# Four transformer layers on eight cores: new order tables, outputs copied out in halves, an MLP layer in four pieces, three evictions on another engine

## The chip, the cores and the metric

The kernel runs on all 8 cores of one Trainium2 chip. Each core works alone on its own inputs; nothing is exchanged between cores. The metric is the device time in microseconds of the slowest core, as a median of several executions. Before the change it is 301.3 us (three runs: 301.14, 301.30 and 301.69).

## The reference, cut to what matters

Input `x` is (2, 512, 128) in fp32, with a condition vector (2, 128) and a context of 77 tokens (2, 77, 128). Four layers follow one another; all have 16 heads of 8 dimensions:

- Layer 0: adaptive layer norm, self-attention over all 512 tokens, cross-attention to the context, MLP 128 -> 512 -> 128 with GELU.
- Layer 1: self-attention in shifted windows of 64 tokens, cross-attention that keeps the 16 largest scores of 77, SwiGLU MLP.
- Layer 2: adaptive layer norm, self-attention over 512 tokens with rotary embedding and an input mask, cross-attention, then `h = gelu(xm @ mlp_W1 + mlp_b1); x = x + g_mlp * (h @ mlp_W2 + mlp_b2)`.
- Layer 3: `out = softmax(q k) v; x = x_q + (out @ Wp + bp)`, cross-attention only.

Each core returns 128 of the 1024 tokens. Layers 0 and 1 are worked out by each core for all 512 tokens of its sequence, since the self-attention of layer 2 needs them as keys; from there on only the core's own 128 tokens are queries.

## The kernel before, in words

Seven stages are numbered 0 to 6: `SELF0, CROSS0, WINDOW, TOPK16, SELF2, CROSS2, CROSS3`. In stages 0 to 3 the 512 tokens are split into four streams of 128 tokens, `b = 0..3`, which are interleaved with each other. From stage 4 (SELF2) only stream 0 is left, so a unit `(s, b)` of the last three stages, (4, 0), (5, 0) and (6, 0), has no other unit beside it and its steps follow one another.

The work is cut into pieces, named tuples such as `("hT", (5, 0), 0)`. For a unit of the last stages they are, in order:

- `ln`, `lnx`: mean and variance on VectorE, the power -0.5 on GpSimd (L767), the normalised tile `xhat` on VectorE (L1077).
- `hT`: TensorE transposes `xhat` into a PSUM bank (L1306), ScalarE takes it out with scale and bias (L923).
- `q`: one fp32 matmul (L1406), taken out by ScalarE (L940 without bias in stage 5, L942 with bias in stage 6).
- `tk`: scores of some heads into a bank (L1430 or L1459), VectorE finds the extreme (L1228), ScalarE exponentiates (L966, result `PQ`).
- `ex`: TensorE transposes the exponentials back into a bank (L1306), ScalarE (L869) or VectorE (L1124) copies them out as `PT`.
- `pv`: one group of four heads is multiplied by the values into a bank named `outputs` (L1608, L1618), groups g = 0 to 3, each 128 columns wide here.
- `save`: ScalarE copies the whole `outputs` bank, 512 columns, into `OG` (L880).
- `oT`: four transposes of `OG`, one a group (L1306); VectorE divides by the sums (L1257, L1258); `onT` transposes again (ScalarE copies, L971); `proj` multiplies (L1491) and VectorE adds into `X` (L1266).
- After stage 5 the MLP: `ln`, `lnx`, `hT` again, then `ha`: the inner layer, 128 -> 512, as four matmuls into one bank (L1498) and four GELUs on ScalarE (L979), then `down` (L1512) and the addition into `X`.

Each fp32 matmul of the last stages shows as two matmul instructions in the profile.

What is run in which order is fixed by tables. `TAKEN` holds for TensorE, VectorE, ScalarE and GpSimd a string of letters; each letter takes the next piece of one of 18 queues. `BANK_DIGITS` says which of six PSUM banks each piece uses, and `FILL_DIGITS` how many columns of bf16 matmuls without use (units of 128 columns, L1322, function `keep_warm`) TensorE runs ahead of a piece; they are issued after the wait for a free bank and before the wait for the piece's operands. The two other banks are the `outputs`, taken in turn by the units. ScalarE needs another activation table for Exp, Gelu and Silu. A load (L851) is written directly behind the last piece that used the table before, wherever the next user stands (`NEXT_TABLE`). Waits are on counters: each piece waits for the piece whose operand it reads and for the reader of its bank's last content.

ScalarE's order at the end of stage 5 is: `tk 3`, table load for Gelu, `ex 3`, `save`, `onT`, `hT`, `ha`, table load for Exp.

## Time and profile before

| what | value |
|---|---|
| median of the runs | 301.3 us |
| profiled execution, its own time | 302.17 us |
| its span, slowest core (core 0) | 300.3 us |
| spans of the eight cores | 293.9 to 300.3 us |
| TensorE busy (core 0) | 270.8 us, 90% |
| VectorE / ScalarE / GpSimd busy | 212.8 / 200.5 / 89.6 us |
| mean granted TensorE clock of the cores | 0.937 to 0.965 |

The profile is one execution. Its span is that of the slowest core, from its first to its last instruction; the rest of the execution's time lies around it. Busy shares are averages over stages of different kinds. The granted clock is given as a share of the full 2.4 GHz, so 0.50 is the lower level of 1.2 GHz.

### The profile page before, as it was taken

What the parts mean: (1) busy time and instruction counts of PE and PEld (TensorE: products, weight loads), DVE (VectorE), ACT (ScalarE), POOL (GpSimd) and SP (SyncE); (2) the same over time, 40 slices, a digit from 0 to 9 for tenths busy, and PEclk for the clock granted to TensorE, in tenths of its full rate; (3) what the DMA queues carried; (4) which work ended last, traced back from release to release, by engine and by line L of the source; (5) the groups of instructions that cost most, each with busy time, mean ns of one, the idle gap of its engine ahead of it and who ended that gap; (6) DMA issues with size and microseconds to landing.
All of it is one profiled execution on the core that took longest, in us unless ns stands there. A gap on an engine that the chain in (4) does not pass through costs nothing.

```text
span 300.3 us, 8142 instructions; the slowest of 8 cores (293.9 to 300.3 us)
## 1 busy us (share of the span) xinstructions
PE 270.8 (90%) x2929; PEld 186.6 (62%) x2929; DVE 212.8 (71%) x862; ACT 200.5 (67%) x558; POOL 89.6 (30%) x140
## 2 busy tenths in 40 slices
PE   7789999999999999999998999677889999778775
PEld 3258476666767776877776877265579767534432
DVE  4868869998771464575899897999989899143231
ACT  4463486689999987685968785597645386435453
POOL 4100119720220551032367454746651000000110
PEclk9998799999999997885999899959999999999999
DMA  6889300000000000000000000000000000000000
GB/s 127 234 274 337 152 2 3 2 4 3 0 8 3 0 2 2 1 4 0 3 0 4 2 2 3 0 2 2 0 3 0 2 2 0 4 0 2 0 1 11
DMA packets 3032, 9.05 MB, mean 30 GB/s; under 512 B 739, under 2 KB 1968, under 8 KB 2608
## 3 DMA queue, kind: packets, MB, share of 16 engines
q1 hardware_dynamic: 2760, 8.48, 9.4%
q8 instruction: 24, 0.39, 0.6%
q14 instruction: 16, 0.13, 0.2%
q10 hardware_dynamic: 232, 0.05, 0.1%
HBM read 8.41 MB, written 0.07 MB: 28 GB/s over the span
## 4 chain that ended last, share of the span: by engine, by line
PE 61%; DVE 21%; ACT 9%; issue 4%; POOL 2%; DMA 1%; ACTq 0%; POOLq 0%; DVEq 0%
PE bank L1306 14%; PE outputs L1603 5%; PE bank L1419 5%; PE bank L1550 5%; PE bank L1358 4%; DVE left L1246 4%; DVE left L1048 3%; PE outputs L1618 3%; DVE top L1240 2%; PE bank L1498 2%; DVE top L1252 2%; PE bank L1366 2%; PE bank L1459 2%; PE bank L1444 2%; PE bank L1399 2%
## 5 line engine op out<-in xcount | busy, mean ns | idle before, releaser
L767 POOL TENSOR_TENSOR rstd<-veps,half_neg 128x1 f32<-128x1 f32 x27 | 15.1, 561 | 133.5 <-DVE veps L1034 133.5
L1221 DVE TENSOR_REDUCE mmax<-bank 128x1 f32<-128x512 f32 x64 | 40.8, 683 | 5.8 <-PE bank L1419 5.5
L867 ACT ACTIVATE PT<-bank 128x512 f32<-128x512 f32 x64 | 34.3, 600 | 6.6 <-PE bank L1550 6.1
L966 ACT ACTIVATE PQ_others<-bank,shift 128x77 f32<-128x77 f32 (+1 forms) x144 | 33.5, 353 | 6.0 <-DVE shift L1249 4.3
L966 ACT ACTIVATE PQ<-bank,shift 128x77 f32<-128x77 f32 (+2 forms) x96 | 28.4, 415 | 7.8 <-DVE shift L1228 6.2
L1228 DVE TENSOR_REDUCE shift<-bank 128x4 f32<-128x308 f32 (+2 forms) x56 | 26.5, 515 | 9.5 <-PE bank L1459 5.7
L1124 DVE COPY PT<-bank 77x512 f32<-77x512 f32 (+2 forms) x32 | 21.3, 682 | 13.5 <-PE bank L1306 13.4
L869 ACT ACTIVATE PT<-bank 77x512 f32<-77x512 f32 (+2 forms) x40 | 23.2, 607 | 8.0 <-PE bank L1306 7.1
L1322 PE MATMUL bank<-spread_out 128*128 128x512 bf16 (+3 forms) x109 | 27.8, 339 | 0.1
L1306 PE MATMUL bank<-ident,PQ_others 128*77 128x128 f32 (+1 forms) x144 | 23.2, 299 | 2.4 <-POOL PQ_others L784 2.1
L1306 PE MATMUL bank<-ident,PQ 128*128 128x128 f32 (+2 forms) x144 | 22.4, 294 | 1.3 <-ACT PQ L966 1.1
L1550 PE MATMUL bank<-QS,KS 99*128 99x256 bf16 x128 | 21.2, 273 | 1.0 <-ACT KS L892 0.7
L1419 PE MATMUL bank<-KS,QS 96*128 96x512 bf16 x64 | 21.9, 396 | 0.1
L1306 PEld LDWEIGHTS bank<-ident,PQ_others 128*77 128x77 f32 (+1 forms) x144 | 17.1, 146 | 7.3 <-ACT OG L977 2.6
L1306 PE MATMUL bank<-ident,xhat 128*128 128x128 f32 x50 | 14.9, 319 | 7.4 <-DVE xhat L1077 2.9
L783 POOL TENSOR_SCALAR left<-left 128x308 f32<-128x308 f32 x16 | 15.7, 982 | 19.6 <-DVE left L1048 13.1
L1306 PEld LDWEIGHTS bank<-ident,PQ 128*128 128x128 f32 (+2 forms) x144 | 16.7, 147 | 7.8 <-ACT PQ L966 4.7
L923 ACT ACTIVATE hT<-bank,M 128x128 f32<-128x128 f32 x23 | 10.6, 462 | 15.7 <-PE bank L1306 15.6
L1257 DVE RECIPROCAL rsum<-bank 128x16 f32<-128x16 f32 x19 | 4.8, 254 | 22.6 <-PE bank L1306 22.5
L1603 PE MATMUL outputs<-PT,V 128*9 128x128 f32 x512 | 18.5, 273 | 0.0
L1266 DVE TENSOR_TENSOR X<-bank,X 128x128 f32<-128x128 f32 x28 | 7.9, 287 | 14.4 <-PE bank L1491 6.9
L1306 PEld LDWEIGHTS bank<-ident,xhat 128*128 128x128 f32 x50 | 6.9, 146 | 16.6 <-DVE xhat L1258 5.1
(163 smaller groups left out, 607.6 us busy)
## 6 DMA issues: line engine op xcount, KB each, us to landing
W<-in_w SPq DMA_DIRECT2D x1, 1920.0 KB, 26.4
ada_then_heads<-in_ada SPq DMA_DIRECT2D x1, 1664.0 KB, 12.0
Wg<-in_raw SPq DMA_DIRECT2D x1, 1088.0 KB, 22.1
rows<-in_row SPq DMA_DIRECT2D x1, 896.0 KB, 18.6
context_then_hidden<-in_wc SPq DMA_DIRECT2D x1, 512.0 KB, 15.2
rope<-in_rope SPq DMA_DIRECT2D x1, 512.0 KB, 22.1
vrows<-in_vrow SPq DMA_DIRECT2D x1, 448.0 KB, 14.2
W<-in_w SPq DMA_DIRECT2D x1, 384.0 KB, 22.0
```

The costliest lines, as they stand in the source:

```text
L783: link(pool.tensor_scalar(taken, taken, NEG, None, ALU.is_le))
L867: act.activation(to, frm, ACT.Exp, scale=SCALE).then_inc(ready_by_scalar.sem, 1)
L869: act.activation(to, frm, ACT.Copy).then_inc(ready_by_scalar.sem, 1)
L966: ins = act.activation(unturned(b, n)[:, k], src[:, k], ACT.Exp, bias=shift[:, b, n % slots, i:i + 1], scale=1.0 if s == TOPK16 else -1.0)
L1124: dve.tensor_copy(turned(x)[0:keys], bank(x)[0:keys, :])\
L1221: dve.tensor_reduce(mmax[:, b, t, h:h + 1], src[:, :], AX, ALU.max).then_inc(empty, 1)
L1228: dve.tensor_reduce(shift[:, b, n % PQ_SLOTS[b], 0:CB[s]], src[:, 0:CB[s] * KEYS[s]].rearrange("p (i k) -> p i k", i=CB[s]), AX, ALU.min)\
L1306: return pe.matmul(to, frm, eye[0:n, 0:n], start=True, stop=True, is_transpose=True)
L1322: pe.matmul(to[:, 0:n], operands[:, 0:P], operands[:, 0:n], start=True, stop=True)
L1419: ins = pe.matmul(to[:, :], QS[0:QK_ROWS, h, at:at + P], KS[0:QK_ROWS, h // 2, :], start=True, stop=True)
L1550: ins = pe.matmul(to[:, at].rearrange("p (h q) -> p h q", h=2), KS[0:ROWS, h // 2, kt * P:(kt + 1) * P], QS[0:ROWS, h:h + 2, b * SH:(b + 1 ...
L1603: ins = pe.matmul(dst, V1[:, kt, v], p[:, 0:n], start=kt == 0, stop=kt == T - 1)
```

## The change

Four things change. Stages 4 to 6 are called the last stages.

1. In the last stages a unit uses both `outputs` banks: groups 0 and 1 go to the first, groups 2 and 3 to the second. There are two `save` pieces, each a copy of 256 columns, and `oT` waits for the first before its first transpose and for the second before its third. The first group of each half waits until the bank's earlier content has been copied out.
2. The inner layer of the MLP of stage 5 (`ha`) is four pieces in four banks, each one fp32 matmul and one GELU. `down` waits for each GELU just ahead of the matmul that reads it.
3. In stages 5 and 6 `hT` (three pieces) and `q` (two pieces) are taken out of PSUM by VectorE, with `tensor_scalar` and `tensor_copy`.
4. All tables are new: the orders of the four engines, the banks, the fill. A new list `LOAD_LATER` puts each of the 12 table loads some pieces later on ScalarE, at most up to just ahead of its next user.

From the tables as they are written: the fill ahead of stage 4's first scores (without the first four pieces of the program, which are unchanged) goes from 15,616 to 12,800 columns, from there on from 28,672 to 23,424 columns. In the last stages the fill ahead of `oT` goes from 896, 1024 and 896 columns to 0, 128 and 128, that ahead of `ha` from 896 to 640, of `down` from 1792 to 0, of `q` from 896 to 640. The order in which units take the `outputs` banks is the same. The second of the 12 table loads stood ahead of `hT (2, 0)` and now stands behind it; the load for Gelu of stage 5 stood ahead of `ex 3` and now stands behind `onT`; the Exp load ahead of stage 4 stood behind `ha (3, 1)` and now stands behind the last `kstack` that ScalarE takes out.

ScalarE's order at the end of stage 4 is now `tk 13`, `save 0`, `ex 2 2`, `tk 14`, `tk 15`, `ex 3 1`, `ex 3 2`, `ex 3 3`, `save 1`, `onT`; in stage 5 `tk 3`, `ex 3`, `save 0`, `save 1`, `onT`, table load, `ha 0` to `ha 3`, table load; in stage 6 `ex 1`, `ex 2`, `ex 3`, `save 0`, `save 1`, `onT`.

```diff
+def a_bank(s):
+    return 1 if s == CROSS2 else HB[s]
+def saves(s):
+    return 2 if s >= SELF2 else 1
 def reader(x):
+    if x[0] in ("hT", "q") and x[1][0] > SELF2:
+        return "V"
...
+LOAD_LATER = [0, 48, 114, 65, 50, 19, 10, 17, 11, 30, 72, 24]
...
-NEXT_TABLE = {x: table_of(y) for x, y in zip(TABLE_USERS, TABLE_USERS[1:]) if table_of(x) != table_of(y)}
+LAST_USERS = [(x, y) for x, y in zip(TABLE_USERS, TABLE_USERS[1:]) if table_of(x) != table_of(y)]
+def pieces_later(x, y, n):
+    return ACT_ORDER[min(ACT_ORDER.index(x) + n, ACT_ORDER.index(y) - 1)]
+NEXT_TABLE = {pieces_later(x, y, n): table_of(y) for (x, y), n in zip(LAST_USERS, LOAD_LATER)}
...
-        def output(u):
-            return outputs[TURNS.index(u) % OUTPUTS]
+        def output(u, n):
+            return outputs[n if saves(u[0]) == OUTPUTS else TURNS.index(u) % OUTPUTS]
+        def before_in_output(u, n):
+            if saves(u[0]) < OUTPUTS:
+                turn_ = TURNS.index(u)
+                return last_save(TURNS[turn_ - OUTPUTS]) if turn_ >= OUTPUTS else None
+            if u[0] > SELF2:
+                return ("save", (u[0] - 1, u[1]), n)
+            return last_save([v for i, v in enumerate(TURNS) if v[0] < SELF2 and i % OUTPUTS == n][-1])
...
-                    act.copy(OG[:, b, n * S:(n + 1) * S], output(x[1])[:, :]).then_inc(saved.sem, 1)
+                    part = slice(n * groups * NQ[s], (n + 1) * groups * NQ[s])
+                    act.copy(OG[:, b, part], output(x[1], n)[:, part]).then_inc(saved.sem, 1)
...
+                if name == "hT":
+                    mod = MOD_OF.get((x[1][0], x[2]))
+                    dve.tensor_scalar(hT[:, x[1][1], 0:P], src[:, 0:P], M[:, mod, 1:2], M[:, mod, 0:1],
+                                      ALU.mult, ALU.add).then_inc(empty, 1)
+                if name == "q" and x[1][0] > SELF2:
+                    s, b = x[1]
+                    if s == CROSS2:
+                        dve.tensor_copy(QC[:, b, 0:NQ[s]], src[:, 0:NQ[s]]).then_inc(empty, 1)
+                    else:
+                        dve.tensor_scalar(QC[:, b, 0:NQ[s]], src[:, 0:NQ[s]], col(f"qc{LAYER[s]}"), None, ALU.add)\
+                           .then_inc(empty, 1)
...
                 if name == "oT":
                     (s, b), t = x[1:]
-                    pe.wait_ge(saved.sem, saved[("save", x[1], G // HB[s] - 1)])
                     for g in range(G):
+                        if g % (G // saves(s)) == 0:
+                            pe.wait_ge(saved.sem, saved[("save", x[1], g // (G // saves(s)))])
...
                     for t in range(TQ[s]):
                         for n in range(NI):
+                            if LAYER[s] != 1 and t == 0 and n % a_bank(s) == 0:
+                                pe.wait_ge(emptied_by_scalar.sem, emptied_by_scalar[("ha", x[1], n // a_bank(s))])
```

## Rows read from the trace of the kernel before

**Rows 1.** The page: busy line, and the granted clock in 40 slices.

```profile
PE 270.8 (90%) x2929; PEld 186.6 (62%) x2929; DVE 212.8 (71%) x862; ACT 200.5 (67%) x558; POOL 89.6 (30%) x140
...
PEclk9998799999999997885999899959999999999999
```

**Rows 2.** Spans and clocks of the cores: span, mean granted clock.

```profile
core 0: 300.3 us, clock 0.943
...
core 3: 293.9 us, clock 0.965
...
core 5: 297.9 us, clock 0.943
```

**Rows 3.** Chain of waits of core 0: start us, us, engine, tile, line.

```profile
109.66 2.02 PE bank L1399 x16
...
163.59 3.52 PE bank L1399 x16
...
235.34 2.01 PE bank L1366 x36
```

**Rows 4.** Chain of waits of core 3, same step as the last of rows 3.

```profile
228.99 2.01 PE bank L1366 x36
```

**Rows 5.** Busy time by engine in a stretch, core 0; granted clock third from the end.

```profile
133.00:144.00 11.00, 11.00 (x58) 7.44 (x56) 6.88 (x32) 7.11 (x28) 3.61 (x6) 0.53 0.01 1
```

**Rows 6.** The same stretch of core 3.

```profile
133.00:144.00 11.00, 10.46 (x137) 8.06 (x133) 9.82 (x61) 10.67 (x34) 4.62 (x8) 1.00 0.01 2
```

**Rows 7.** Timeline of stage 4's end: start, us, engine, instruction, [idle before <- releaser].

```profile
254.15 0.60 ACT L869 ACTIVATE PT<-bank 128x512 f32<-128x512 f32 x1 [0.50 <-PE bank L1306]
...
259.72 0.59 ACT L880 COPY OG<-outputs 128x512 f32<-128x512 f32 x1 [1.26 <-PE outputs L1608]
...
260.36 0.66 PE L1306 MATMUL bank<-ident,OG 128*128 128x128 f32 x4 [0.21 <-ACT OG L880]
```

**Rows 8.** Groups by form from 255 us: xcount | busy, mean ns | idle before.

```profile
L923 ACT ACTIVATE hT<-bank,M 128x128 f32<-128x128 f32 x3 | 1.4, 458 | 8.3 <-PE bank L1306 8.3
...
L1077 DVE TENSOR_SCALAR xhat<-X,mv,rstd 128x128 f32<-128x128 f32 x3 | 1.0, 345 | 2.0 <-POOL rstd L767 2.0
...
L1258 DVE TENSOR_TENSOR xhat<-bank,rsum 128x128 f32<-128x128 f32 x3 | 0.9, 292 | 0.1
...
L971 ACT COPY hT<-bank 128x128 f32<-128x128 f32 x3 | 0.8, 266 | 5.2 <-PE bank L1306 5.2
...
L942 ACT ACTIVATE QC<-bank,cols 128x128 f32<-128x128 f32 x1 | 0.4, 368 | 0.6 <-PE bank L1406 0.6
...
L940 ACT ACTIVATE QC<-bank 128x128 f32<-128x128 f32 x1 | 0.3, 278 | 0.6 <-PE bank L1406 0.6
```

**Rows 9.** Timeline of stage 5's end.

```profile
271.74 1.28 ACT L851 ACT_TABLE_LOAD   x1
...
271.86 0.64 PE L1306 MATMUL bank<-ident,PQ 128*77 128x128 f32 x4
...
273.14 0.58 ACT L869 ACTIVATE PT<-bank 77x512 f32<-77x512 f32 x1
...
273.77 0.41 PE L1618 MATMUL outputs<-PT,ctx_V 77*9 77x128 f32 x8 [0.71 <-ACT PT L869]
...
274.24 0.59 ACT L880 COPY OG<-outputs 128x512 f32<-128x512 f32 x1 [0.53 <-PE outputs L1618]
```

**Rows 10.** Timeline of the last MLP, and the first matmul pair of `proj`.

```profile
276.89 0.49 PE L1491 MATMUL bank<-Wg,hT 128*128 128x128 f32 x2
...
280.39 1.16 PE L1498 MATMUL bank<-hT,W 128*128 128x128 f32 x8 [0.17 <-ACT hT L923]
...
281.59 1.14 ACT L979 ACTIVATE context_then_hidden<-bank,cols 128x128 f32<-128x128 f32 x4 [1.25 <-PE bank L1498]
...
282.78 1.16 PE L1512 MATMUL bank<-Wg,context_then_hidden 128*128 128x128 f32 x8 [0.48 <-ACT context_then_hidden L979]
```

**Rows 11.** TensorE's timeline at stage 2's first matmuls, behind a table load.

```profile
109.66 1.58 PE L1399 MATMUL bank<-hT,W 128*128 128x128 f32 x12 [0.28 <-ACT hT L923]
```

More of the change, by code:

```diff
@@ L201, in sums @@
         return []
-    last = kt == (T - 1 if s == SELF0 else 0) and g % HB[s] == HB[s] - 1
-    return [("pv", u, g, kt)] + ([("save", u, g // HB[s])] if last else [])
+    groups = G // saves(s)
+    last = kt == (T - 1 if s == SELF0 else 0) and g % groups == groups - 1
+    return [("pv", u, g, kt)] + ([("save", u, g // groups)] if last else [])
 def maxima_of(u):
@@ L236, in post @@
         out += normed_by(u, 1) + [("hT", u, 1)]
-        out += [(n, u, i) for i in range(NI // HB[s]) for n in (("ha", "hb") if LAYER[s] == 1 else ("ha",))]
+        out += [(n, u, i) for i in range(NI // a_bank(s)) for n in (("ha", "hb") if LAYER[s] == 1 else ("ha",))]
         out.append(("down", u))
@@ L609, in bank, with emptied @@
             return banks[BANK_OF[x][0]]
+        def emptied(x):
+            count = emptied_by_vector if reader(x) == "V" else emptied_by_scalar
+            return count.sem, count[x]
         def ready(x):
@@ L875, in do @@
                     (s, b), n = x[1:]
[L876 removed]
+                    groups = G // saves(s)
+                    act.wait_ge(summed.sem, summed[("pv", x[1], (n + 1) * groups - 1, T - 1 if s == SELF0 else 0)])
                     if s and n == 0:
                         act.wait_ge(filled.sem, filled[("oT", (s - 1, b), TQ[s - 1] - 1)])
[L880 removed]
+                    part = slice(n * groups * NQ[s], (n + 1) * groups * NQ[s])
+                    act.copy(OG[:, b, part], output(x[1], n)[:, part]).then_inc(saved.sem, 1)
                 if x in (("k", BOTH), ("q", BOTH)):
@@ L973, in do @@
                     (s, b), n = x[1:]
-                    for j in range(HB[s]):
-                        i, frm = n * HB[s] + j, src[:, j * NQ[s]:(j + 1) * NQ[s]]
+                    for j in range(a_bank(s)):
+                        i, frm = n * a_bank(s) + j, src[:, j * NQ[s]:(j + 1) * NQ[s]]
                         if LAYER[s] == 1:
@@ L1494, in piece @@
                     (s, b), n = x[1:]
-                    pe.wait_ge(emptied_by_scalar.sem, emptied_by_scalar[("hT", x[1], 1)])
+                    pe.wait_ge(*emptied(("hT", x[1], 1)))
                     wname = f"up{LAYER[s]}" + (name[1] if LAYER[s] == 1 else "")
-                    for j in range(HB[s]):
-                        ins = pe.matmul(to[:, j * NQ[s]:(j + 1) * NQ[s]], w(wname, n * HB[s] + j), hT[:, b, 0:NQ[s]],
+                    for j in range(a_bank(s)):
+                        ins = pe.matmul(to[:, j * NQ[s]:(j + 1) * NQ[s]], w(wname, n * a_bank(s) + j), hT[:, b, 0:NQ[s]],
                                         start=True, stop=True)
@@ L1568, in sum_values @@
                 n = NQ[s]
-                to = output(u)
+                half, starts = divmod(x[2], G // saves(s))
+                to = output(u, half)
                 items = items_of(x)
@@ L1575, in sum_values @@
                 if takes_output(x):
-                    turn_ = TURNS.index(u)
                     pe.wait_ge(s_vset, OUTPUTS)
-                    if turn_ >= OUTPUTS:
-                        before = TURNS[turn_ - OUTPUTS]
-                        pe.wait_ge(saved.sem, saved[("save", before, G // HB[before[0]] - 1)])
-                    for half in {SELF0: (0,), WINDOW: (b,), SELF2: range(NS)}.get(s, ()):
-                        pe.wait_ge(emptied_by_vector.sem, emptied_by_vector[("v", (s, half))])
+                    for other in {SELF0: (0,), WINDOW: (b,), SELF2: range(NS)}.get(s, ()):
+                        pe.wait_ge(emptied_by_vector.sem, emptied_by_vector[("v", (s, other))])
+                if takes_output(x) or saves(s) == OUTPUTS and starts == 0:
+                    if before_in_output(u, half) is not None:
+                        pe.wait_ge(saved.sem, saved[before_in_output(u, half)])
                 def source(item, j):
```

64 lines of the change are left out of this document (31 added, 33 removed).

## The prediction

> **What bounds the kernel now.** I read the page first, then the spans of the cores, then the chain of waits of several cores, then the timeline of the chain's last 45 us. The page shows TensorE busy 90% of the span and its granted clock below full in several slices from the fourth to the thirtieth; in the last ten it is full [rows 1]. The spans differ by 6.4 us though all cores run the same program: core 0 takes 300.3, core 3 293.9, and the next slowest, core 5, 297.9 [rows 2]. The chain shows where: the same step, the 36 matmuls of L1366 just ahead of stage 4, starts at 235.34 us on core 0 and at 228.99 on core 3 [rows 3, 4]. From there to the end core 0 takes 300.3 - 235.34 = 64.96 us and core 3 takes 293.9 - 228.99 = 64.91. So the kernel has two parts. In the first 235 us four streams keep TensorE full, and the order and the clock decide. In the last 65 us one unit is left: the chain goes from engine to engine and every instruction on it counts at its full duration.
>
> What separates the cores in the first part is the clock. From 133 to 144 us core 0 has TensorE busy for all 11.00 us at a granted clock of 0.53, nearly the 1.2 GHz level, and core 3 has 1.00 [rows 5, 6]. Over the whole, (1 - 0.943) x 2 x 300.3 = 34 us of core 0 lie at the lower level and (1 - 0.965) x 2 x 293.9 = 21 us of core 3's [rows 2]. Those 13.6 us (unrounded) go with 6.35 us of delay at L1366, so a microsecond at the lower level costs about 0.47 us there.
>
> All durations below are of the profiled execution, which took 302.17 us with a span of 300.3, 1.87 us around it. The median of the runs is 301.3, 0.87 lower; I subtract the worked-out gain from the median.
>
> **Part 1, outputs in halves.** In stage 4 the last values end, ScalarE copies 512 columns in 0.59 us, and four transposes take 0.66 [rows 7]. A copy of 128 columns takes 0.266 [rows 8], so a column costs (0.586 - 0.266) / 384 = 0.83 ns and a copy of 256 columns 0.37. The chain now holds only the second copy: 0.21 us less. The transposes of groups 0 and 1 run ahead of it. Two matmul instructions end 0.49 us after the first starts where each is half an fp32 matmul [rows 10]; of the four transposes the last ends at 0.66, with 0.33 for one and 0.11 for each further, so two take 0.44: 0.22 less. Together 0.43 a stage. If TensorE doesn't get the first two done ahead, 0.21 is left; if only one transpose's latency counts, it is 0.55. The added copy is 0.37 us on ScalarE. In stage 4 it stands between `tk 13` and `ex 2 2`, where ScalarE sat idle for 0.50 us before 254.15 [rows 7], and the values of groups 0 and 1 that it waits for stand ahead of `ex 2 2` in TensorE's order, so what is queued behind it (`ex 2 2`, `tk 14`, `tk 15`) waits no longer than before. Without that cover it would cost 0.37. In stages 5 and 6 it stands between `ex 3` and the second copy, beside the 0.41 us of the last group's values [rows 9]. Three stages: 0.43 x 3 = 1.29, bounds 0.6 and 1.65. The wait of group 2 for the second bank is on a copy of stage 3, long done; it costs nothing unless the order before stage 4 fails.
>
> **Part 2, the table load in stage 5.** ScalarE has ended its exponentials by 271.74, loads the table in 1.28 us and begins the copy of `ex 3` only at 273.14, 1.40 later. Its transposes ended at 271.86 + 0.64 = 272.50 [rows 9]. With the load gone the copy starts at about 272.53: 0.61 us less; bounds 0.5 (the start-up of the copy) and 0.64. What is late next is TensorE itself, with the transposes and the values of the groups before. The load now stands behind `onT`, whose result `proj` reads at 276.89, and the first GELU starts at 280.9 (part 4): 4 us of room for 1.4 [rows 9, 10]. Without that room it would cost the 1.4 again. The other loads: the second, now behind `hT (2, 0)`, lets that tile out 1.4 us earlier, but TensorE sat idle there for 0.28 us only [rows 11], because other streams fill it; I count 0.3 and no more, and it stands with part 5. The Exp load ahead of stage 4 moves to the wait for the first scores; I count nothing.
>
> **Part 3, evictions on VectorE.** ScalarE takes `hT` out in 0.458 us, three times on the chain [rows 8]. VectorE isn't seen doing this form. The nearest rows are a `tensor_scalar` with two per-partition operands from SBUF, 0.345, and a tensor_tensor from PSUM, 0.292 [rows 8]. I take 0.34: 0.12 less each, 0.36 in all, bounds 0 (two operands and PSUM together cost as much as on ScalarE) and 0.50. `q` in stage 5 goes from 0.278 to about 0.28: nothing. In stage 6 it goes from 0.368 to 0.34: 0.03, at most 0.08. VectorE is otherwise idle at those points, and its next step (the minima) waits for this very result. Together 0.39, bounds -0.05 and 0.6.
>
> The rows show ScalarE at 0.278, 0.368 and 0.458 us with none, one and two per-partition operands [rows 8]. The Trainium skill ("ScalarE: Activation LUTs", What ACT_TABLE_LOAD costs) says that each such operand adds about 93 ns, and the trace agrees with 90. Against the change speaks its "VectorE: DVE Perf Modes", Specifications: VectorE sits closer to SBUF and ScalarE closer to PSUM. Here a PSUM read without per-partition operands is 0.292 on VectorE against 0.266 on ScalarE, so by placement alone the five evictions would lose 5 x 0.03 = 0.15 us; by the operands they gain, and the operands are the larger term.
>
> **Part 4, the inner layer in four pieces.** Before, eight matmul instructions take 1.16 us from 280.39, then four GELUs 1.14 from 281.59, then `down` 1.16 from 282.78 to 283.95 [rows 10]. Now the first pair is out after 0.49 us as in `proj` [rows 10], at 280.88, so the first GELU starts 0.68 us earlier, at 280.91. Pairs follow at (1.16 - 0.49) / 3 = 0.22 us, GELUs at 0.29, so ScalarE is the slower one. I give each GELU 0.30 for its extra wait: the fourth starts at 281.81 and ends at 282.18 (a single one with a bias is 0.37 [rows 8]). The first three pairs of `down` are done under it; the last ends 0.04 + 0.49 later, at 282.71. Gain 283.95 - 282.71 = 1.24 us. If the waits cost 0.1 us a GELU it is 0.9; with none 1.35. The fill of 1792 columns ahead of `down` stood beside the GELUs, so leaving it out gives nothing by itself.
>
> **Part 5, the new order and fill of the first 235 us.** The pieces are the same, most are moved by a few places, and 2,816 fewer columns of fill are run. No row says which core meets which clock. Two bounds come from the cores themselves: they run one program and reach L1366 6.35 us apart [rows 3, 4], so a new draw can give that much either way. The slowest now is 2.4 us beyond the next [rows 2], which is rather on the unlucky side. I take 0.3 us of gain here, beside the 0.3 of the second load.
>
> **Sum.** 1.29 + 0.61 + 0.39 + 1.24 = 3.53 us in the last stages, bounds 0.6 + 0.5 - 0.05 + 0.9 = 1.95 and 1.65 + 0.64 + 0.6 + 1.35 = 4.24. With 0.6 of part 5 it is 4.1 us: the profiled execution's 302.17 becomes 298.1, and with the 0.87 us by which the median lies below it, 301.3 - 4.1 = 297.2 us.
>
> **The rivals.**
> (a) The first part gains too: with the new tables no core has core 0's long stretch, the slowest stands where core 5 does or better. For it: core 0's 133 to 144 us [rows 5]. Against: every core has several such stretches. Another 2.4 us: about 294.5.
> (b) The last stages lose the full clock for a stretch, since 5,248 of 28,672 columns of fill are gone there and TensorE idles while it waits in the MLP. The clock was full throughout [rows 1]. The same 16 matmuls took 2.02 us at full clock and 3.52 where it had fallen [rows 3], 1.74 times. A stretch of 6.5 us of which 37% is TensorE on the chain (some 15 of 40 us) costs 6.5 x 0.37 x 0.74 = 1.8 us: 299.0. The Trainium skill ("TensorE: Matmul & The Clock Gate", Part 1: The HAM clock gate) says that the default state is throttled and activity releases it, which is what would act here; against it stands that the fill ahead of `hT`, 2,700 columns each, stays.
> (c) Slower: the slowest core meets one more stretch at the lower clock between 115 and 170 us, where TensorE is the bound. One of 10 us as on core 0 costs 10 x 0.47 = 4.7 us, more than the last stages give: 301.3 - 3.5 + 4.7 = 302.5. It decides from 7.5 us on. For it: the fill is thinned by 18% in the first part, and it was core 0 alone that had this. Against: the slowest core already carries 34 us of it.
> (d) The copies and pieces don't overlap as worked out (the first half waits for the second, or each wait costs 0.1 us more) and the order gives back the rest: about 300.9, no difference.
>
> **How the numbers follow.** Forecast 0.55, (a) 0.17, (b) 0.10, (c) 0.12, (d) 0.06. Predicted 297.2 us; its own range is 295.7 to 298.9, from the bounds 1.95 and 4.24 with 1 us for the order. The range over all cases reaches (a) and (b): 293.8 to 300.6. A measurement of this kernel can tell about 0.2% (0.6 us) from no change. Faster by more: the forecast, (a), (b): 0.82. Same: most of (d): 0.05. Slower: (c) and the rest of (d): 0.13.
>
> **What would show it.** From L1366's 36 matmuls to the end every core takes about 61.4 us instead of 64.9; if that holds and the time misses, part 5 was wrong. No table load between the exponentials and `ex 3` of stage 5. L880 shows six copies of 256 columns at 0.37 us in the last stages, and two transposes after the last. `hT` is a VectorE row of about 0.34 us. The stretch from L1498's first matmul to L1512's last is 2.3 us instead of 3.56. The granted clock is 1.00 from 235 us on. The forecast is wrong if that stretch shows less than 0.9, or if the slowest core's step L1366 starts later than 238 us.

## The result and the profile after

The changed kernel takes 291.25 us (median of 4 runs, 291.01 to 292.31); beside it the kernel before took 301.5. The ratio of the times is 0.9695, with a 95% interval from 0.9648 to 0.9743: 3.05% faster, or 10.2 us between the medians, where 4.1 us had been predicted. Ratios, here and below, leave out executions in which one die ran longer and at a lower clock than the other, and those more than 1.5% above the fastest of their kernel, so a ratio need not be the quotient of two medians.

The page of the changed kernel, the lines that answer to [rows 1]:

```profile
PE 261.1 (90%) x2912; PEld 181.6 (63%) x2912; DVE 213.6 (74%) x867; ACT 199.3 (69%) x556; POOL 89.7 (31%) x140
...
PEclk9999979999999997999999879779999999999999
```

TensorE is busy for 9.7 us less, though only 17 matmul instructions are gone. These are fill: 8,064 columns fewer in all, and by the two pages 27.8 us of fill (L1322) have become 24.6 (L1378). The rest goes with the higher clock. Six of the 40 slices show a granted clock below 9, none below 7; before there were eight, two of them at 5 [rows 1]. The spans of all its cores, against [rows 2]:

```profile
core 0: 288.5 us, clock 0.965
core 1: 287.8 us, clock 0.964
core 2: 286.7 us, clock 0.974
core 3: 289.2 us, clock 0.965
core 4: 287.0 us, clock 0.980
core 5: 286.7 us, clock 0.976
core 6: 287.3 us, clock 0.974
core 7: 287.4 us, clock 0.970
```

The spans lie 2.5 us apart, not 6.4, and no core is below 0.964. In the chain of waits, the step that the prediction set as the border (L1366's 36 matmuls, now L1422) is on the slowest core, 3:

```profile
227.77 2.07 PE bank L1422 x36
```

On core 0, the slowest before, that step started at 235.34 [rows 3]. From there to the end it is 289.2 - 227.77 = 61.43 us, against 64.96 and 64.91 before. So of the 11.1 us between the two slowest cores' spans 3.5 come from the last stages and 7.6 from the part ahead of them. The stretch that set core 0 apart before [rows 5] and another early one, now, again on core 0 (busy time by engine; third from the end the granted clock):

```profile
24.00:48.00 24.00, 22.10 (x189) 15.80 (x186) 21.46 (x58) 14.89 (x30) 8.22 (x15) 1.00 0.32 114
133.00:144.00 11.00, 10.50 (x131) 8.30 (x133) 10.54 (x74) 9.87 (x31) 5.99 (x10) 1.00 0.01 2
```

The same first stretch of core 0 in the kernel before:

```profile
24.00:48.00 24.00, 23.02 (x146) 15.63 (x143) 18.59 (x52) 13.67 (x29) 4.74 (x8) 0.86 0.38 133
```

On core 0 both stretches now run at the full level, and VectorE gets 21.46 us of work done between 24 and 48 us instead of 18.59. The other cores show 1.00 in both as well, but for core 3, with 0.93 in the first. In the kernel before all eight cores show 0.86 in the first.

The last stages. The end of stage 4 on core 3, answering to [rows 7]; the end of stage 5, answering to [rows 9]; and `proj` and the last MLP, answering to [rows 10]; all one timeline:

```profile
250.83 1.06 PE L1663 MATMUL outputs<-PT,V 128*9 128x128 f32 x32 [0.89 <-ACT PT L912]
...
251.95 0.37 ACT L925 COPY OG<-outputs 128x256 f32<-128x256 f32 x1 [1.26 <-PE outputs L1663]
...
252.85 0.26 DVE L1313 RECIPROCAL rsum<-bank 128x16 f32<-128x16 f32 x1 [4.45 <-PE bank L1362]
...
263.62 0.64 PE L1362 MATMUL bank<-ident,PQ 128*77 128x128 f32 x4
...
264.36 0.59 ACT L912 ACTIVATE PT<-bank 77x512 f32<-77x512 f32 x1 [0.88 <-PE bank L1362]
264.85 0.36 ACT L925 COPY OG<-outputs 128x256 f32<-128x256 f32 x1
...
265.00 0.41 PE L1673 MATMUL outputs<-PT,ctx_V 77*9 77x128 f32 x8 [0.19 <-ACT PT L912]
...
265.47 0.37 ACT L925 COPY OG<-outputs 128x256 f32<-128x256 f32 x1 [0.27 <-PE outputs L1673]
...
266.37 0.26 DVE L1313 RECIPROCAL rsum<-bank 128x16 f32<-128x16 f32 x1 [2.25 <-PE bank L1362]
...
267.66 1.28 ACT L894 ACT_TABLE_LOAD   x1
...
271.14 1.16 PE L1555 MATMUL bank<-hT,W 128*128 128x128 f32 x8 [0.23 <-DVE hT L1212]
271.67 1.14 ACT L1024 ACTIVATE context_then_hidden<-bank,cols 128x128 f32<-128x128 f32 x4 [2.51 <-PE bank L1555]
...
272.18 1.17 PE L1568 MATMUL bank<-Wg,context_then_hidden 128*128 128x128 f32 x8
...
273.39 0.29 DVE L1322 TENSOR_TENSOR X<-bank,X 128x128 f32<-128x128 f32 x1 [2.30 <-PE bank L1568]
```

The same points in the kernel before, core 0, which the prediction had not shown:

```profile
258.60 1.06 PE L1608 MATMUL outputs<-PT,V 128*9 128x128 f32 x32 [1.17 <-ACT PT L869]
...
261.05 0.26 DVE L1257 RECIPROCAL rsum<-bank 128x16 f32<-128x16 f32 x1 [5.16 <-PE bank L1306]
...
275.57 0.26 DVE L1257 RECIPROCAL rsum<-bank 128x16 f32<-128x16 f32 x1 [3.21 <-PE bank L1306]
...
283.98 0.29 DVE L1266 TENSOR_TENSOR X<-bank,X 128x128 f32<-128x128 f32 x1 [4.52 <-PE bank L1512]
```

From the last values' first matmul to the reciprocal stage 4 took 261.05 - 258.60 = 2.45 us and takes 252.85 - 250.83 = 2.02. Stage 5 took 275.57 - 273.77 [rows 9] = 1.80 and takes 266.37 - 265.00 = 1.37. The table load stands at 267.66, behind `onT`, beside work of other engines. The MLP, from its first matmul to the eviction into `X`, took 283.98 - 280.39 [rows 10] = 3.59 and takes 273.39 - 271.14 = 2.25: the first GELU starts 0.53 us after the first matmul, not 1.20. The groups by form from 245 us, answering to [rows 8]:

```profile
L925 ACT COPY OG<-outputs 128x256 f32<-128x256 f32 x6 | 2.2, 367 | 2.0 <-PE outputs L1663 1.5 <-PE outputs L1673 0.5
L1212 DVE TENSOR_SCALAR hT<-bank,M 128x128 f32<-128x128 f32 x3 | 1.2, 411 | 1.3 <-PE bank L1362 1.3
...
L1219 DVE TENSOR_SCALAR QC<-bank,cols 128x128 f32<-128x128 f32 x1 | 0.4, 352 | 0.6 <-PE bank L1462 0.6
L1217 DVE COPY QC<-bank 128x128 f32<-128x128 f32 x1 | 0.3, 292 | 0.6 <-PE bank L1462 0.6
```

The half copy is 0.367 us. VectorE's `hT` is 0.411 against ScalarE's 0.458.

### The profile page after: what moved, and what is told of

It reads as the page before. It is cut to its first block, busy times and chain, and to the rows that moved or that the text cites. A ratio compares the mean times of both kernels' runs of the same rounds, so it can differ in the third digit from the quotient of the medians.

```text
span 289.2 us, 8117 instructions; the slowest of 8 cores (286.7 to 289.2 us)
## 1 busy us (share of the span) xinstructions
PE 261.1 (90%) x2912; PEld 181.6 (63%) x2912; DVE 213.6 (74%) x867; ACT 199.3 (69%) x556; POOL 89.7 (31%) x140
## 4 chain that ended last, share of the span: by engine, by line
PE 61%; DVE 18%; ACT 12%; issue 6%; POOL 2%; DMA 1%; DVEq 0%; ACTq 0%
PE bank L1362 17%; PE outputs L1658 5%; PE bank L1378 4%; PE bank L1606 4%; PE bank L1475 4%; ACT PQ_others L1011 3%; PE outputs L1673 3%; PE bank L1500 3%; DVE mmax L1277 2%; ACT L894 2%; PE bank L1568 2%; PE bank L1414 2%; PE bank L1555 2%; ACT PT L912 2%; PE bank L1515 2%
## 5 line engine op out<-in xcount | busy, mean ns | idle before, releaser
L910 ACT ACTIVATE PT<-bank 128x512 f32<-128x512 f32 x64 | 34.9, 602 | 9.1 <-PE bank L1606 8.7
L1378 PE MATMUL bank<-spread_out 128*128 128x512 bf16 (+3 forms) x92 | 24.6, 357 | 2.8 <-ACT PQ_others L1011 2.0
L1606 PE MATMUL bank<-QS,KS 99*128 99x256 bf16 x128 | 20.5, 273 | 1.8 <-DVE ctxT L1335 1.3
L1362 PE MATMUL bank<-ident,PQ 128*128 128x128 f32 (+2 forms) x144 | 20.2, 278 | 1.5 <-ACT PQ L1011 1.1
L1362 PE MATMUL bank<-ident,xhat 128*128 128x128 f32 x50 | 14.6, 312 | 7.3 <-DVE xhat L1122 3.2
L1475 PE MATMUL bank<-KS,QS 96*128 96x512 bf16 x64 | 20.9, 396 | 0.0
L826 POOL TENSOR_SCALAR left<-left 128x308 f32<-128x308 f32 x16 | 15.7, 980 | 16.6 <-DVE left L1093 16.5
L1362 PEld LDWEIGHTS bank<-ident,PQ 128*128 128x128 f32 (+2 forms) x144 | 15.9, 140 | 7.5 <-ACT PQ L1011 4.5
L1322 DVE TENSOR_TENSOR X<-bank,X 128x128 f32<-128x128 f32 x28 | 7.8, 286 | 16.2 <-PE bank L1548 11.7
L1362 PEld LDWEIGHTS bank<-ident,xhat 128*128 128x128 f32 x50 | 6.9, 144 | 16.5 <-DVE xhat L1122 4.5
L968 ACT ACTIVATE hT<-bank,M 128x128 f32<-128x128 f32 x20 | 9.3, 467 | 11.0 <-PE bank L1362 9.2
```

The lines of the kernel that those rows point to most:

```text
L826: link(pool.tensor_scalar(taken, taken, NEG, None, ALU.is_le))
L910: act.activation(to, frm, ACT.Exp, scale=SCALE).then_inc(ready_by_scalar.sem, 1)
L1362: return pe.matmul(to, frm, eye[0:n, 0:n], start=True, stop=True, is_transpose=True)
L1378: pe.matmul(to[:, 0:n], operands[:, 0:P], operands[:, 0:n], start=True, stop=True)
L1475: ins = pe.matmul(to[:, :], QS[0:QK_ROWS, h, at:at + P], KS[0:QK_ROWS, h // 2, :], start=True, stop=True)
L1606: ins = pe.matmul(to[:, at].rearrange("p (h q) -> p h q", h=2), KS[0:ROWS, h // 2, kt * P:(kt + 1) * P], QS[0:ROWS, h:h + 2, b * SH:(b + 1 ...
```

## The experiments

Two quantities are used throughout. **Time at the lower level**: a stretch of this kernel shows a granted clock of 1.00 (2.4 GHz) or about 0.5 (1.2 GHz), so a core's share at the lower level is (1 - mean clock) x 2, and times its span that is microseconds. **The constant**: over 92 executions of fourteen kernels, of those that the ratios count, eight cores each, a least-squares fit span = constant of the kernel + slope x time at the lower level gives one slope, 0.34 us of span for each microsecond at the lower level. By this fit the constant is what the kernel would take with the full clock throughout; no kernel ran so. Of the kernel before the fit has 15 executions; with all 33 on record the slope stays 0.34 and its row reads 285.8, 27.9 and 36.2. All runs together (the median in us is of all executions; mean and slowest core are us at the lower level, averaged over those that the ratios count):

```
kernel                                     median  ratio [95%]             constant  mean  slowest core
before                                     301.5   1                       285.7     27.3  36.2
changed                                    291.25  0.9695 [.9648, .9743]   281.9     17.2  22.0
x1 old front, new last stages              297.8   0.9876 [.9810, .9942]   281.8     28.0  37.1
y4 new front, old last stages              295.28  0.9854 [.9777, .9931]   285.5     16.7  22.3
x2 new order up to stage 0's end only      297.69  0.9779 [.9666, .9893]   282.3     22.7  27.5
x3 new order from stage 0's end only       295.56  0.9805 [.9748, .9863]   282.0     25.9  32.7
x4 changed, every table load early         294.86  0.9819 [.9741, .9897]   284.1     19.5  27.9
z2 as x1, loads late                       299.09  0.9939 [.9890, .9989]   283.1     31.5  40.0
y1 before, modulation pieces apart         301.05  1.0018 [.9970, 1.0066]  286.7     28.1  36.1
y2 before, fill ahead of those pieces      304.52  1.0059 [.9956, 1.0162]  286.9     28.2  35.1
z1 as x1, no fill in the front             298.65  0.9921 [.9882, .9960]   280.7     38.8  48.6
y3 changed, no fill in the front           295.19  0.9849 [.9766, .9933]   280.4     31.8  35.3
z3 changed, front fill spread evenly       305.68  1.0140 [1.0083, 1.0198] 285.9     37.6  49.2
z4 changed, front fill doubled             292.22  0.9717 [.9651, .9782]   282.8     15.4  23.9
```

"Front" is all up to the border step, about the first 228 to 235 us; x2 and x3 have the new last stages too. The ratio, mean and slowest core of x2 rest on two of its seven executions, the fastest two. Beside x1 to x4 the kernel before had a median of 302.78, which their ratios go by.

**Do the two parts of the change add, and how much is each?** x1 takes the changed kernel and puts back, for all pieces ahead of stage 4's last rounds, the order, banks and fill of before.

```diff
 # TAKEN, BANK_DIGITS, FILL_DIGITS: up to piece 455 of TensorE those of before
-LOAD_LATER = [0, 48, 114, 65, 50, 19, 10, 17, 11, 30, 72, 24]
+LOAD_LATER = [0, 0, 0, 0, 0, 0, 0, 0, 0, 0, 72, 24]
```

> The tables, banks, fill and table loads of the kernel before up to stage 4's first scores, and the changed last stages (halves, four pieces, evictions on VectorE, their fill, the Gelu load behind onT). Theory A (the gain is in two places, the last stages give only what the prediction worked out, 3.5 us): 297.8 us, every core takes about 61.5 us from the 36 matmuls ahead of stage 4 to the end, and reaches them when the kernel before does (229 to 235 us). Rival B (the last stages act back on the slowest core and give the 10 us): 292 us.

Measured 297.8 us. Against before, the constant falls by 3.9 and the time at the lower level stays (28.0 against 27.3, slowest core 37.1 against 36.2). The last stages take 61.3 to 61.9 us on every core. They are worth what was predicted (Theory A), and by the fit nothing else changes with them; in this trace the cores reach the border at 225.6 to 234.2 us, some of them earlier than the 229 expected.

y4 is the other half: the new front with the last stages of before (outputs in one copy, the inner layer in one piece, evictions on ScalarE).

```diff
-LOAD_LATER = [0, 48, 114, 65, 50, 19, 10, 17, 11, 30, 72, 24]
+LOAD_LATER = [0, 48, 114, 65, 50, 19, 10, 17, 11, 30, 0, 0]
 # TAKEN, BANK_DIGITS, FILL_DIGITS: up to piece 455 those of the changed kernel
```

> The new order, banks, fill and table loads up to stage 4's first scores with the last stages of the kernel before (one copy, one MLP piece, evictions on ScalarE, old fill and old place of the last two table loads). Theory L (last stages give 3.5 us on every core, the front gives the rest through the clock of the slowest core, and they add): 291.3 + 3.5 = 294.8 us, 65 us from the 36 matmuls to the end, mean time at the lower clock 17 us a core. Rival B (the parts don't add; the new last stages are needed for the front's gain): above 298 us.

Measured 295.28. The last stages are back at 65.1 to 65.2 us and the constant at 285.5, that of before within 0.2. The time at the lower level is that of the changed kernel: 16.7. So the whole gain of the front shows as clock: by the fit, old and new front would take the same time with equal clocks. In the constants the two parts add. In the ratios x1 gives 1.24% and y4 1.46%, together 2.7% of the 3.05%; the intervals leave room for the rest.

**Is one half of the front enough?** x2 has the new order only up to the end of stage 0, x3 only from there.

```diff
 # x2: tables of the changed kernel up to piece 247 of TensorE, then those of before up to piece 455
 # x3: tables of before up to piece 247, then those of the changed kernel with its LOAD_LATER
 # x2 has the LOAD_LATER of x1 (loads of the front early)
```

> As x1_last_only, but with the new order also from the start to the end of stage 0 and the first table load behind it (some 110 us); the middle, 110 to 235 us, is the old one. In the two traces the cores reach stage 2's first scores 3.1 us earlier (median) after the change. Theory A (each stretch's new order gives its own share, and the shares add): 297.8 - 3.1 = 294.7 us. Rival C (the gain hangs on the lower clock alone, and a shift of the start only moves the stretches at the lower level elsewhere): no gain over x1_last_only, 297.8 within 0.6, with as many microseconds at the lower clock per core as there.

> As x1_last_only, but with the new order, fill and table loads from the end of stage 0 on (110 us to the end); the first 110 us are the old ones. The medians of the cores moved by a further 2.6 us between stage 2's first scores and stage 4's stacks. Theory A: 297.8 - 2.6 = 295.2 us, and the slowest core lies within 2.5 us of the others. Rival C: 297.8 us within 0.6. Rival D (the slowest core's excess of 2.4 us comes from the old middle alone): 292.8 us.

The tables show each half giving a part: 22.7 and 25.9 us on average at the lower level against 28.0 with neither and 17.2 with both. For x3 the time agrees, 295.56 us where Theory A had 295.2. For x2 it is less sure: all its seven executions have 25.1 us on average and a median of 297.69, which is x1's time and what Rival C said. So the first half alone lowers the time at the lower level a little, and whether it gains time is open. Neither half carries the gain alone. x3 also has the late loads and x2 has not, so the two differ in more than the place.

**The late table loads.** x4 is the changed kernel with every load straight behind its last user.

```diff
-LOAD_LATER = [0, 48, 114, 65, 50, 19, 10, 17, 11, 30, 72, 24]
+LOAD_LATER = [0, 0, 0, 0, 0, 0, 0, 0, 0, 0, 0, 0]
```

> The changed kernel with every table load directly behind the last user of the table before (LOAD_LATER all 0), nothing else. Theory A (the order does it, loads stand beside other streams' work; only stage 5's load, 0.6 us, is on a chain of its own): 291.3 + 0.6 + 0.3 = 292.2 us. Rival E (the later loads are the unexpected gain, up to 1.4 us for each of the five that moved): 295 to 297 us.

It loses 1.2% (0.9819 against 0.9695, with intervals that just touch), more than Theory A had and nearly the 295 to 297 us of Rival E: 2.2 us in the constant, of which some 0.5 is the load of stage 5 (below), and 6 us at the lower level on the slowest core, 2 us by the slope. Of the ten loads of the front four stand later in the changed kernel: the second by one piece, the seventh by one, the ninth by eight, the tenth by six. At the seventh the trace shows what a piece is worth. Core 1 of x4, where the load stands ahead of `hT`, and with it of the matmuls that the next SiLU waits for:

```profile
187.64 1.81 ACT L1011 ACTIVATE PQ_others<-bank,shift 128x77 f32<-128x77 f32 x8
189.47 1.28 ACT L894 ACT_TABLE_LOAD   x1
...
193.48 1.14 ACT L1022 ACTIVATE OG<-bank,cols 128x128 f32<-128x128 f32 x4 [2.17 <-PE bank L1555]
```

Core 1 of the changed kernel, where it stands behind `hT`:

```profile
188.09 1.82 ACT L1011 ACTIVATE PQ_others<-bank,shift 128x77 f32<-128x77 f32 x8
...
190.28 1.28 ACT L894 ACT_TABLE_LOAD   x1
...
192.42 1.14 ACT L1022 ACTIVATE OG<-bank,cols 128x128 f32<-128x128 f32 x4 [0.65 <-PE bank L1555]
```

From the exponentials to the SiLU it is 193.48 - 187.64 = 5.84 us against 192.42 - 188.09 = 4.33, and 1.5 us more on each of the other cores too. How much of it reaches the end wasn't followed. The next test is whether late loads are worth that anywhere. z2 is x1 with the changed kernel's counts.

```diff
-LOAD_LATER = [0, 0, 0, 0, 0, 0, 0, 0, 0, 0, 72, 24]
+LOAD_LATER = [0, 48, 114, 65, 50, 19, 10, 17, 11, 30, 72, 24]
```

> The old order of the first 235 us with its own fill, the new last stages, and in addition the activation table loads of the first 235 us put later by the changed kernel's counts of pieces. Theory: the late loads gave 1.2% in the changed kernel because its order was written around them; here the same counts move five of ten loads, three of them by a piece or two, and the gain is 0 to 1 us: 296.8 to 297.8 us. Rival (the late load by itself is worth the same anywhere): 1.2% less than 297.8, 294.2 us.

Measured 299.09, outside both expectations and no faster than x1: 1.3 us more in the constant and 3.5 us more at the lower level, though the intervals of the ratios overlap. By the tables four of the ten loads move here, by one, two, nine and seven pieces, and not five. So the same counts, which gain in one order, gain nothing in the other. Why wasn't traced; a late load that its user has to wait for would do it, but no row here shows that.

**The stretch at 24 to 48 us.** The new order moves the pieces `mod 1` to `mod 3`, short one-column matmuls, apart. In the trace of before a stretch at the lower level followed them. y1 puts only those apart, in the kernel before.

```diff
-... ("mod", 1), ("mod", 2), ("mod", 3) close together
+... mx, ("mod", 1), mx, kstack, mx, mx, mx, ("mod", 2), mx, mx, qstack, mx, mx, kstack, ("mod", 3), mx, mx
```

> The kernel before, with one thing moved on TensorE and VectorE: the three pieces mod 1 to mod 3 (12 matmul instructions of one column each), which stood within 6 us with four wide matmuls between them, stand at distances of five to six wide pieces, as in the changed kernel; banks by position, all else as before. Theory L (the lower clock follows stretches in which TensorE's work is many tiny matmuls, and the missing 6 us are the slowest core's shorter time at the lower clock): the stretch of about 6.8 us at 1.2 GHz from 28 us on is gone on most cores, mean time at the lower level 28 -> 21 us a core, slowest core 6.8 x 0.37 = 2.5 us faster, ratio 0.992. Rival O (the order's own waits): the stretch at 28 us stays or its absence gives nothing: ratio 1.000 within 0.002.

y2 leaves their place and runs 1,024 columns of fill ahead of each.

```diff
 # FILL_DIGITS: those of before, and 8 units (1,024 columns) ahead of each of mod 1, mod 2, mod 3
```

> The kernel before with 1024 columns of fill ahead of each of mod 1, mod 2 and mod 3 (six matmuls of 512 columns, six times 0.22 us = 1.3 us of TensorE's time added), order unchanged. Theory L: the stretch at the lower clock from 28 us on goes or shortens as in y1_mods_apart, and pays for the added work: ratio 0.992 to 0.998. Rival O: the added work costs 1.3 us or is hidden: 1.000 to 1.004, and the clock is as before.

Neither gains (1.0018 and 1.0059; y2 lies above both its expectations, with a wide interval). In the trace of y1 the stretch came some 4 us later and shorter on six of eight cores and not at all on two: 3.0 us on average between 24 and 48 us instead of 6.8. But over all executions the mean stays, 28.1 against 27.3, so as much lies elsewhere in the kernel instead. These pieces alone don't explain the new order's gain. What in it takes this stretch away without giving it back isn't found.

**What the fill does.** y3 is the changed kernel without the 12,800 columns of fill of the front.

```diff
 # FILL_DIGITS: those of the changed kernel, with 0 at the 21 places ahead of piece 455 of TensorE
```

> The changed kernel without the 12,800 columns of fill ahead of stage 4's first scores (the first four pieces and the last stages keep theirs). Theory L: without it cores spend more time at the lower clock between 110 and 235 us, mean 17 -> 24 us or more, slowest core 294 us or more. Rival F (the fill there is without effect, the order alone keeps the clock): 291.3 us within 1, and the time at the lower clock as after the change.

Theory L holds. The work it saves is real (constant 1.5 us lower), and it loses 3.9 us all the same: on average 14.6 us more at the lower level. z1 does the same to x1, whose old order carries 15,616 columns.

> The old order of the first 235 us with the new last stages, and without the 15,616 columns of fill that the old order has there. With that fill the time was 297.8 us and the cores spent 28 us on average at the lower level. Theory P (what counts is where the fill stands; the old places did little): the average stays at 28 to 32 us, and about 2 us of TensorE's work goes, so 295.5 to 297.5 us. Rival N (the old fill did as much as the new, whose loss cost 15 us at the lower level): 40 us or more at the lower level, 300 to 302 us.

I had expected the old fill to do little, and it does more: without it 10.8 us more lie at the lower level, while the constant falls by 1.1, and the time hardly moves (298.65 against 297.8), between the two expectations. These four kernels make a table of two by two, all with the new last stages (mean us at the lower level; median time):

```
             no front fill     own front fill
old order    38.8   298.65     28.0   297.8
new order    31.8   295.19     17.2   291.25
```

The order, with its banks and its late loads (x4: 2.3 us of the mean), takes 7.0 us off the mean without any fill. The fill takes 10.8 in the old order and 14.6 in the new, with 18% fewer columns: 0.69 against 1.14 us for 1,000 columns. Busy time by engine in two stretches of core 4 (the granted clock third from the end), first of z1:

```profile
148.00:180.00 32.00, 29.42 (x449) 23.05 (x449) 27.84 (x168) 24.78 (x90) 17.69 (x24) 0.89 0.01 3
180.00:212.00 32.00, 23.67 (x155) 16.68 (x159) 30.45 (x228) 22.85 (x65) 19.34 (x25) 0.79 0.00 1
```

The same two stretches of y3:

```profile
148.00:180.00 32.00, 29.34 (x449) 22.52 (x449) 27.29 (x174) 24.27 (x88) 17.58 (x24) 0.89 0.01 2
180.00:212.00 32.00, 21.81 (x178) 16.86 (x178) 30.73 (x225) 22.10 (x63) 19.75 (x26) 0.79 0.01 2
```

And of the changed kernel:

```profile
148.00:180.00 32.00, 29.22 (x461) 21.80 (x461) 29.19 (x188) 24.73 (x90) 17.99 (x26) 1.00 0.01 3
180.00:212.00 32.00, 24.73 (x203) 18.22 (x201) 30.70 (x219) 21.69 (x61) 20.61 (x27) 0.89 0.00 1
```

Without fill both orders show 0.89 and 0.79 on this core; with its fill the changed kernel has 1.00 and 0.89. Core 4 is the best one of y3 (the others show 0.79 to 0.84 and 0.68 to 0.79), so the averages below count for more. From 180 us TensorE is idle for a third of the time in y3 (21.81 of 32) while VectorE is busy for 30.73: VectorE bounds, and fill has gaps of TensorE to stand in. Summed over stretches of 4 us and averaged over the cores of the profiled execution, the time at the lower level lies here (us):

```
             24-48   100-148   148-180   180-212
before        6.8      7.3       5.6       8.5
x1            6.0      3.9       4.7       8.1
z1            5.5      6.0       7.2      15.0
y3            0.0      1.2      10.8      16.6
changed       0.4      2.1       5.1       6.4
z3            0.0      4.7      15.6      16.5
```

Up to 148 us the new order keeps the clock nearly up even with no fill (y3: 1.2 us). From 148 to 212 us it does not: 27.4 us without fill, more than the 22.2 of the old order (z1). There its fill brings them down to 11.5, the old fill to 12.8 (x1). So 14.6 against 10.8 doesn't compare places of fill alone: the new order had more to win back.

**Amount or place?** z3 spreads the same 12,800 columns evenly.

```diff
 # FILL_DIGITS: 128 columns ahead of each of 100 pieces between stage 1 and stage 4,
 # in place of 21 places in the front with 128 to 2,688 columns
```

> The changed kernel with its 12,800 columns of fill of the part from stage 1 to stage 4 spread evenly: 128 columns ahead of each of 100 pieces, instead of 21 places of 128 to 2,688. Theory P (the places count): TensorE is busy anyway at most of the 100 places, the average time at the lower level rises from 17 us to 24 to 30, and the time to 293.5 to 295.5 us. Rival N (the amount alone counts): 17 us and 291.3 us as before.

Measured 305.68, 5% more than the changed kernel and slower than before: far worse than expected. The constant rises by 5.5 us over that of y3. Six fill matmuls of 512 columns take 1.31 us at 178.81 us of core 4 in the changed kernel, so 12,800 columns are some 5.5 us (an estimate): nothing of the fill is hidden, where at the 21 places all but 1.5 us was. And it keeps no clock: 37.6 us at the lower level, more than with no fill. The same stretches of core 4 in z3:

```profile
148.00:180.00 32.00, 30.41 (x347) 23.23 (x347) 24.44 (x166) 20.64 (x78) 14.74 (x19) 0.72 0.01 2
180.00:212.00 32.00, 25.92 (x217) 19.54 (x215) 27.13 (x194) 20.39 (x60) 17.83 (x25) 0.69 0.01 2
```

On average over the cores the first stretch is lower than with no fill (15.6 us against 10.8), the second alike (16.5 against 16.6). So the same columns are worth much or nothing by how they are spread. z3 changes their places and the length of the pieces together (two thirds of the changed kernel's columns stand at six places of 896 to 2,688), and no run parts the two.

z4 doubles the fill at the places of the changed kernel.

```diff
 # FILL_DIGITS: each of the 21 digits of the front doubled, the largest to 35 units (4,480 columns); 24,704 columns
```

> The changed kernel with the columns of fill at its 21 places of the first 228 us doubled (the largest to 4,480; 24,704 in all instead of 12,800). Leaving them out took 1.6 us of work away and added 15 us at the lower level. If fill still keeps the clock up (theory P), the average time at the lower level goes from 17 to 8 to 12 us and gives back about 2.5 us for 1.5 to 3 us of more work: 290.5 to 292 us. If what is left at the lower level lies where no fill stands (rival M, the stretches before 160 us), it stays at 14 to 17 us and the time is 293 to 295 us.

Measured 292.22, 0.9717 [0.9651, 0.9782], not to be told from the changed kernel. The mean goes from 17.2 to 15.4, as Rival M had it, the constant up by 0.9: the one pays for the other. More fill at these places gives nothing, and no kernel tried here beats the changed one.

## Why the prediction missed

**What bounds, and the border.** The two-part split holds on every core, and the parts add in the fit: 3.9 us in the constant for the one (x1), nothing but clock for the other (y4).

**Part 1, halves: 0.43 a stage.** Measured 0.43 in stage 4 and 0.43 in stage 5 (stage 6 is taken to be the same), with the half copy at 0.367 for the estimated 0.37.

**Part 2, the table load: 0.61.** From the last transposes to the last values stage 5 took 273.77 - 271.86 = 1.91 [rows 9] and takes 265.00 - 263.62 = 1.38: 0.53, inside the bounds. The copy starts 0.10 us after the transposes' end, not 0.03.

**Part 3, evictions: 0.39.** Mis-sized. `hT` is 0.411 on VectorE, not 0.34, so three of them give 0.05 each; `q` gives 0.02 in stage 6 and loses 0.01 in stage 5. Together some 0.15. The 0.345 row that I took as nearest reads SBUF; this one reads PSUM, with the same two operands and the same size. That is 0.066 us more for the source alone. The Trainium skill ("VectorE: DVE Perf Modes", Why PSUM operands drop a tier) says that a PSUM source leaves VectorE only one read port, so that fp32 elements pass at half the rate which `tensor_scalar` has from SBUF. By its clock of 0.96 GHz 128 columns are 0.133 us at the single rate and 0.067 at the double one; the estimate by that page, 0.345 + 0.067 = 0.412, agrees with the trace's 0.411, though no run here parts the rate from what else a PSUM read costs. I had weighed the placement rule of the same page and not this one.

**Part 4, four pieces: 1.24.** Measured 3.59 - 2.25 = 1.34. Four GELUs take 1.14 us, as before, 0.285 each: the extra waits, for which I had made each 0.30, cost nothing.

The terms sum to 0.43 x 3 + 0.53 + 0.15 + 1.34 = 3.3, and the border to the end gives 3.5 for the predicted 3.53. The near agreement of the sums hides that part 3 gave less and part 4 more. The other 0.2 us lies between the border and the last values of stage 4: 258.60 - 235.34 = 23.26 before, 250.83 - 227.77 = 23.06 now. I had counted nothing for the pieces' new order there, and didn't trace it further.

**Part 5, the front: 0.6. This is the step that failed**; measured it is some 6.5 us (x1's 297.8 to 291.25) or 6.2 (301.5 to y4's 295.28), 5.5 and 4.4 by the ratios. Three things went wrong in it.
First, I read the spread among the cores as a draw that a new order would only repeat, since "no row says which core meets which clock". But every core of before had a low stretch from some 28 us on, 6.6 to 6.8 us of it at the lower level. And I had looked at cores 0 and 3 alone: the stretch that I took for core 0's own stands on core 5 too, which makes "core 0 alone" in rival (c) false. Core 5 of the kernel before:

```profile
133.00:144.00 11.00, 11.00 (x100) 7.71 (x98) 7.07 (x47) 6.73 (x20) 3.63 (x5) 0.50 0.01 2
```

Which cores meet that one no row tells. But a place that all cores share belongs to the order (y1, which changed the order, moved it by 4 us), and the two-by-two table shows both order and fill to set how much there is: the mean over the cores goes from 28.0 to 17.2, which a luckier core can't do.
Second, the fill. I read "2,816 fewer columns" as thinner cover and put it under the slower rival (c). The number doesn't tell what fill holds: 18% fewer columns kept 14.6 us off the lower level instead of 10.8 (y3, z1, in different orders), and the same number evenly spread kept none (z3).
Third, the late loads got 0.3 us from one idle gap [rows 11]. The prediction names the second and the Exp load ahead of stage 4 and passes over the seventh and the ninth; the seventh alone takes 1.5 us out of ScalarE's order (x4). In this order they are worth 1.2% with that of stage 5.
The price of a microsecond at the lower level was too high as well: 0.47 from two cores of one execution, 0.34 from 92 executions. So the price is not what made the prediction too small; the number of microseconds was missed.

**The rivals and the range.** Rival (a), the first part gains too, was the case that came, and core 0's long stretch, which it named, is gone; but so is much of every core's, which it did not say. Its price, 2.4 us to where core 5 stood, was a third of the truth. With the slope, 36.2 - 22.0 = 14.2 us less on the slowest core are 4.8, and 3.8 in the constant make 8.6 of the 9.7 us between the medians of the executions in the fit; the last microsecond the fit leaves open. The range's low end, 293.8, came from (a) and not from the bound that part 5 itself had given, 6.35 us: with 3.5 that is 301.3 - 9.9 = 291.4. Two of its sums don't come out either: 2.4 us below 297.2 is 294.8 and not 294.5, and 1.95 and 4.24 with 1 us to either side of the 0.6 give 295.5 to 299.8 for the forecast's own range and not 295.7 to 298.9. The measured time lies outside both. Rival (b) came on cores 1 and 5, where the last stages took 62.03 and 62.04 us and 3.4 us lay at the lower level. Two stretches of core 1 in the changed kernel:

```profile
250.00:260.00 10.00, 8.27 (x43) 4.05 (x43) 4.16 (x13) 2.66 (x12) 0.55 (x1) 0.86 0.00 0
260.00:270.00 10.00, 8.21 (x73) 4.70 (x72) 4.20 (x11) 4.48 (x13) 1.00 (x2) 0.97 0.01 2
```

It cost 0.6 us on cores that are not the slowest. The same stretch stands on five cores of x1. With the old last stages it is on none of the kernel before's trace, but on two of y1's, so the thinner fill isn't shown to bring it. Rivals (c) and (d) didn't come.

**What stays open**: which moves of the new order keep the clock up to 148 us. Putting the modulation pieces apart isn't it (y1, y2), and each half of the order gives only a part (x2, x3).

## What to carry to other kernels

When the cores of one program differ by their clock, compare where their low stretches lie before calling it chance: a stretch at the same place on every core belongs to the order, and a new order can remove it. The number of fill columns doesn't tell what they are worth: here the same 12,800 kept 14.6 us off the lower level for 1.5 us of work, or kept none for 5.5 us. Look for gaps that another engine makes, and take the fill away once as an experiment to see what it holds. Follow every table load that moves, not only the one on the last chain: one piece was worth 1.5 us of an engine's order. Carry a term's own bounds through to the range, above all when the term is the one without a row.

## What was not expected of the hardware

A microsecond at the lower level cost 0.34 us of span in a kernel whose TensorE is busy for 90% of the span; work that TensorE alone sets would lose 0.5 us when 2.4 GHz become 1.2. The four kernels of the two-by-two table have their constants within 1.5 us of each other and differ by 7.4 us in time.
Fill in 100 pieces of 128 columns left the clock lower than no fill at all, 37.6 us at the lower level on average against 31.8: on core 4 0.72 and 0.69 in the two stretches above, against 0.89 and 0.79, though TensorE was busy for longer (30.41 and 25.92 us against 29.34 and 21.81).
